# VectorE's normalising, closing and rotary operations placed among the maximum scans of an attention kernel

## The edit

`normalise` and `finish` become generators that stop after each operation. In a unit, the operations that are not scans are drawn one at a time, one ahead of every second scan; what is left when the unit's scans are through follows in a run. Half 1 of the group before is normalised in unit 2 (unit 1 in group 0, as it was) and no longer in unit 9; half 0 in unit 7 and no longer in unit 9. A closing is drawn in the unit after its projection, and a rotary operation in unit 1 or 3 ahead of the first scan, and no longer in unit 0 or 2 behind the last.

```diff
@@ -710,6 +710,7 @@
 TURN_UNIT = 9
 QK_UNIT = {0: 0, 2: 1}
 V_UNIT = {3: 0, 4: 1}
+HALF0_UNIT = 7
 D_UNIT = {5: 0, 6: 1, 7: 2, 8: 3}
 NBUF = 3
 POOL_TERMS = (5,)
@@ -1158,22 +1159,25 @@
                     dve.wait_ge(m3, q + 1)
                     dve.tensor_tensor(m_parts[:, 2], m_rest[:, :, :], m_parts[:, 1], ALU.subtract).then_inc(m_split, 1)
 
-                def normalise(b, g, q, half):
+                def normalise(q, half):
 
                     k = q * 2 + half
+                    blocks = o_turned[:, half].rearrange("p (t d) -> p t d", d=32)
                     dve.wait_ge(o_done, k + 1)
                     dve.transpose(o_turned[:, half], o_sum[:, half]).then_inc(turned_done, 1)
-
-                    blocks = o_turned[:, half].rearrange("p (t d) -> p t d", d=32)
+                    yield
                     dve.wait_ge(turned_done, k + 1)
                     dve.reciprocal(o_inv[:, half], blocks[:, :, HD:HD + 1]).then_inc(inv_done, 1)
+                    yield
                     dve.wait_ge(inv_done, k + 1)
                     dve.tensor_tensor(blocks[:, :, 0:HD], blocks[:, :, 0:HD],
                                       o_inv[:, half].to_broadcast([P, HALF // 32, HD]), ALU.mult).then_inc(scaled_done, 1)
+                    yield
                     if not isinstance(q, int) or q >= 1:
                         dve.wait_ge(o_in[half], q * 64)
                     dve.wait_ge(scaled_done, k + 1)
                     dve.transpose(o_norm[:, half], o_turned[:, half]).then_inc(norm_done, 1)
+                    yield
 
                 def finish(b, j):
 
@@ -1211,26 +1218,38 @@
                             dve.wait_ge(out_sent[1], b * 32)
                         counts, done = plan(first, last, g), 0
                         for u in range(NU):
-                            if not (last and g == NG - 1):
-                                for c in range(done, done + sum(counts[u])):
-                                    reduce(q + 1, c)
-                                done += sum(counts[u])
-                                if u == TURN_UNIT - 1:
-                                    split_max(q + 1)
-                            if u == 0 and not (last and g >= NG - AHEAD):
-                                turn(target(b, g, AHEAD)[2], 0)
-                            if u == 2 and not (last and g >= NG - AHEAD):
-                                turn(target(b, g, AHEAD)[2], 1)
-                            if u == (1 if g == 0 else TURN_UNIT) and not (first and g == 0):
-                                normalise(b, (g - 1) % NG, q - 1, 1)
-                            if u == TURN_UNIT:
-                                normalise(b, g, q, 0)
-                            if u in D_UNIT and g == 0 and not first:
-                                finish(b - 1, D_UNIT[u])
+                            def between():
+                                if u == 1 and not (last and g >= NG - AHEAD):
+                                    turn(target(b, g, AHEAD)[2], 0)
+                                    yield
+                                if u == 3 and not (last and g >= NG - AHEAD):
+                                    turn(target(b, g, AHEAD)[2], 1)
+                                    yield
+                                if u == (1 if g == 0 else 2) and not (first and g == 0):
+                                    yield from normalise(q - 1, 1)
+                                if u - 1 in D_UNIT and g == 0 and not first:
+                                    yield from finish(b - 1, D_UNIT[u - 1])
+                                if u == HALF0_UNIT:
+                                    yield from normalise(q, 0)
+
+                            others, n = between(), 0
+                            find_max = not (last and g == NG - 1)
+                            for c in range(done, done + sum(counts[u]) * find_max):
+                                if n % 2 == 0:
+                                    next(others, None)
+                                reduce(q + 1, c)
+                                n += 1
+                            done += sum(counts[u])
+                            for _ in others:
+                                pass
+                            if find_max and u == TURN_UNIT - 1:
+                                split_max(q + 1)
                 per_batch(dve, body)
-                normalise(B, NG - 1, B * NG - 1, 1)
+                for _ in normalise(B * NG - 1, 1):
+                    pass
                 for j in range(4):
-                    finish(B - 1, j)
+                    for _ in finish(B - 1, j):
+                        pass
 
             @block.tensor
             def _(pe):
```

## The program it belongs to

```python
def apply_rope(x):                       # x: B, S, heads, 16
    x1, x2 = jnp.split(x, 2, axis=-1)
    return x * cos + jnp.concatenate([-x2, x1], axis=-1) * sin

qkv = (xn @ w_qkv).reshape(B, S, 3, 16, 16)
Q, K, V = apply_rope(qkv[:, :, 0]), apply_rope(qkv[:, :, 1]), qkv[:, :, 2]
attn = jnp.einsum('bqhd,bkhd->bhqk', Q, K) * scale
attn = softmax(where(causal, attn, -1e9))
s = jnp.einsum('bhqk,bkhd->bqhd', attn, V).reshape(B, S, dim) @ w_proj + b_proj
out = x + s * silu(ffn(xn))
```

## The kernel as it stood

| | before |
|---|---|
| time, median of 3 executions | 4169.98 us (4159.58 to 4170.26) |
| the profiled execution's span | 4165.4 us |
| granted TensorE clock, mean of the span | 0.943 |
| PE, weight load, DVE, ACT, POOL busy | 86%, 44%, 61%, 48%, 39% |
| chain that ended last, by engine | PE 48%, DVE 9%, issue 7%, ACT 5% |
| chain, maximum scans (line 1143) | 5% of the span |
| maximum scans, whole span | 3072, 1551.3 us busy, 680.2 us idle before them |

### Its profile

One profiled execution on the slowest core, in us unless ns is written; L12 is line 12 of the kernel. 1 busy time (PEld: TensorE's weight loads), 2 busy tenths in 40 slices (PEclk: granted clock), 3 DMA queues, 4 the chain that ended last, 5 costly groups with the idle time before them and its releaser, 6 DMA issues.

```text
span 4165.4 us, 79245 instructions
## 1 busy us (share of the span) xinstructions
PE 3571.0 (86%) x22400; PEld 1846.2 (44%) x22400; DVE 2544.2 (61%) x5861; ACT 1999.9 (48%) x4384; POOL 1604.4 (39%) x1991
## 2 busy tenths in 40 slices
PE   8999999945546999899898898989889898898997
PEld 5555555533322444444444344444444444344443
DVE  3444444432215777677777777777677777677775
ACT  2333333311102656565565655656565565555665
POOL 1111111146645444444454444444443443444431
PEclk9999999967767999999999999999999999999999
DMA  3222222246642232232223222232222222222221
GB/s 111 91 91 91 91 88 88 81 144 147 150 89 66 51 84 65 61 73 57 77 55 80 69 62 74 54 80 65 63 70 56 80 52 79 69 61 73 55 72 45
DMA packets 273933, 323.59 MB, mean 78 GB/s; under 512 B 81520, under 2 KB 198000, under 8 KB 273280
## 3 DMA queue, kind: packets, MB, share of 16 engines
q1 hardware_dynamic: 214112, 219.98, 19.0%
q0 software_dynamic: 54816, 81.91, 8.8%
q10 hardware_dynamic: 4608, 16.78, 1.0%
HBM read 115.44 MB, written 83.92 MB: 48 GB/s over the span
## 4 chain that ended last, share of the span: by engine, by line
PE 48%; DVE 9%; issue 7%; ACT 5%; SPq 1%; ACTq 0%; DVEq 0%; POOL 0%; DMA 0%; POOLq 0%
PE ps_o L1310 14%; PE ps_m L1278 11%; PE ps_s L1297 10%; PE ps_x L1252 5%; DVE mx L1143 5%; ACT probs L1088 3%; PE ps_m L1281 2%; PE ps_s L1300 2%; PE ps_x L1324 2%; PE ps_x L1266 2%; DVE s_d L1184 1%; DVE mx L1148 1%; ACT gate L1062 1%; DVE s_d L1188 1%; ACT L1062 0%
## 5 line engine op out<-in xcount | busy, mean ns | idle before, releaser
L1143 DVE TENSOR_REDUCE mx<-ps_m 128x1 f32<-128x512 f32 (+3 forms) x3072 | 1551.3, 551 | 680.2 <-PE ps_m L1281 464.7
L1088 ACT ACTIVATE probs<-ps_s 128x512 f32<-128x512 f32 (+3 forms) x3072 | 1302.2, 494 | 642.5 <-PE ps_s L1300 467.6
L1297 PE MATMUL ps_s<-qs,ks 99*128 99x512 bf16 (+3 forms) x3072 | 892.4, 337 | 159.8 <-ACT probs L1088 113.9
L1278 PE MATMUL ps_m<-ks,qs 96*128 96x512 bf16 (+3 forms) x3072 | 933.5, 335 | 34.3 <-DVE mx L1143 25.3
L1310 PE MATMUL ps_o<-probs,v 128*32 128x512 f32 (+3 forms) x6144 | 666.4, 506 | 0.1
L1297 PEld LDWEIGHTS ps_s<-qs,ks 99*128 99x128 bf16 x3072 | 287.7, 99 | 653.2 <-ACT probs L1088 381.0
L1278 PEld LDWEIGHTS ps_m<-ks,qs 96*128 96x128 bf16 x3072 | 297.2, 99 | 543.7 <-DVE mx L1143 378.2
L388 PE MATMUL ps_gu<-xnT,w_gu 128*128 128x512 f32 x1024 | 453.9, 599 | 10.9 <-DVE act L314 10.9
L1281 PE MATMUL ps_m<-mask_qk,ident_bf 128*128 128x128 bf16 x2048 | 449.9, 224 | 0.0
L1300 PE MATMUL ps_s<-mask_kq,ident_bf 128*128 128x128 bf16 x2048 | 425.0, 222 | 0.0
L990 POOL DMA_DIRECT2D oT<-o_norm x512 | 244.3, 485 | 271.8 <-DVE o_norm L1176 252.2
(11 more groups left out here) (111 smaller groups left out, 3921.6 us busy)
## 6 DMA issues: line engine op xcount, KB each, us to landing
qs<-part SPq DMA_DIRECT2D x1280, 32.0 KB, 2.0
ks<-part SPq DMA_DIRECT2D x1280, 32.0 KB, 2.0
x_t<-in_L_attn_x_dram SPq DMA_DIRECT2D x32, 512.0 KB, 4.2
table_dram<-xn SPq DMA_DIRECT2D x32, 512.0 KB, 3.0
xnT_dram<-xnT ACTq DMA_DIRECT2D x32, 512.0 KB, 2.8
y_dram<-y_t POOLq DMA_DIRECT2D x32, 512.0 KB, 3.4
e_w_gu<-fn_expert_gate_up_w_dram SPq DMA_DIRECT2D x64, 256.0 KB, 2.9
xT<-xnT_dram SPq DMA_DIRECT2D x32, 512.0 KB, 3.9
```

The lines of the kernel that those rows point to most:

```text
L1088: act.activation(probs[:, u % 2, h, 0:w], ps_s[:, (u * GH + h) % NBUF, 0:w], ACT.Exp, scale=HD ** -0.5).then_inc(p_done, 1)
L1143: dve.tensor_reduce(mx[:, kh, h, qt:qt + 1], ps_m[:, c % NBUF, 0:w], AX_X, ALU.max).then_inc(mx_done, 1)
L1278: last = pe.matmul(ps_m[:, c % NBUF, 0:w], qs[g][0:NT, h, qt * P:(qt + 1) * P], ks[g][0:NT, h, kh * HALF:kh * HALF + w], start=True, stop= ...
L1297: last = pe.matmul(ps_s[:, (u * GH + h) % NBUF, 0:w], ks[g][0:NT + NPART, h, kt * P:(kt + 1) * P], qs[g][0:NT + NPART, h, q0:q0 + w], star ...
```

## A guess before measuring

No engine was taken as full alone: late VectorE scans stop TensorE through three PSUM buffers. 4170 + 100 + 17 - 32 = 4255 us, put at 4250 because slack at ScalarE may take up a little; range 4185 to 4300 us.

## On the chip

Slower: a run takes 3.3% more time than it did.

| | before | after |
|---|---|---|
| time, median of 4 | 4165.02 us (4159.58 to 4170.26) | 4300.70 us (4299.15 to 4306.19) |
| ratio | | 1.033, 95% interval 1.0316 to 1.0345 |
| the profiled execution's span | 4165.4 us | 4299.8 us |
| granted TensorE clock, mean | 0.943 | 0.937 |
| PE, DVE busy | 86%, 61% | 84%, 57% |

The kernel is 135.7 us slower, 0.7 us above the range's upper end. The profile's page of the kernel after: the busy times, the chain that ended last, and the rows of the scans, of their weight loads and of the output projection (busy us, mean ns, idle us before, releaser).

What follows compares the result with a forecast made beforehand.

Steps and rivals of the forecast that it cites:

- TensorE waits for late scans, so VectorE work among the scans costs time, and work in unit 9 was free: Attention stretch: 247.1 us of TensorE's idle time put down to scans; outside group 0, normalisations in unit 9 cost nothing.
- Half of the added 4.16 us in each of 48 groups, 100 us: Both normalisations moved among the scans: half their 4.16 us lengthens each of 48 groups by 2.1 us, adding 100 us.
- VectorE's idle time over units 0 to 8, some 7 us a group: VectorE's gaps among the scans, unevenly spread: 10.8 us a group without a seam of 3.52 us leaves some 7 us.
- Half 0 in group 0, 17 us: In the 16 groups 0, half 0's normalisation adds 2.08 us, half of it counted: 17 us.
- The interleaving in group 0 returns 32 us: Five runs in each of 16 groups 0 were supposed to hold TensorE 0.4 us longer than spread operations: 32 us back.
- The half-1 normalisation of group 0 stops being a run: In group 0, half 1's operations would be spread, as one of five runs supposed to return 0.4 us each.
- The rotary operations and each closing's first operation keep their place in the order: In the instruction order, the rotary operation and each closing's first operation stay where they were; no time was given.

## Afterwards

### Why the prediction named the right side and too small a loss

The change took the kernel from 4165.0 to 4300.7 us. The main causes of the 136 us are two of its moves: half 1 normalised in unit 2, which alone cost 66 us, and the closings spread among the scans, which alone cost 51 us (49 us came back when only they were put back in the changed kernel). Half 0 in unit 7 of group 0 adds 18 us with the closings in runs and 25 us with them spread. Both main moves make TensorE wait for late scans or closings, and a part of their cost comes by its clock.

- *TensorE waits for late scans, so VectorE work among the scans costs time, and work in unit 9 was free.* Right in direction, and it gave the side of the result.
- *Half of the added 4.16 us in each of 48 groups, 100 us.* The mechanism holds, the size does not: with group 0 as before and both halves moved in groups 1 to 3 the kernel took 4233.4 us, 69 us more than before. TensorE's waits for the scans, 25.1 us before, were 47.0 us with half 1 in unit 2 alone. Nor is it an even half. Half 1 in unit 2 alone gave 4225.1 us, a ratio of 1.0156, and the same half in unit 7 gave 4162.7 us, 1.0003. Half 0 in unit 7 of those groups adds little: the kernel with both was 69 us and the one with half 1 alone 66 us above the kernel before measured beside it, and the intervals of their ratios overlap. VectorE's idle time over units 0 to 8, some 7 us a group, was the wrong average: unit 2 had at most a gap of 0.28 us to give.
- *Half 0 in group 0, 17 us.* Near: 18 us with the closings in runs (4251.6 against 4233.4 us), and 25 us with them spread as in the change (4300.7 against 4275.5 us). That half of its work counts was a guess with no row behind it.
- *The interleaving in group 0 returns 32 us.* This is the step that failed, and it failed in sign. That a run holds TensorE 0.4 us longer than spread operations was supposed; no row showed it. Spreading the closings costs 49 to 51 us, so the step was off by some 80 us, more than the whole miss of 51 us (136 against 85, the sum that the prediction worked out before it rounded down); the 100 us that were 69 hid the rest. Before, the multiplication and the addition of a closing, 0.69 us each, ran while TensorE projected the next quarter for 1.99 us: the run was in a shadow. Spread, they stand behind scans whose matmuls come after that projection. VectorE then idles for 1.76 us, does them late, and the next projection waits for the closing behind them: that wait went from 3.8 us over the attention to 34.5 us with the closings alone spread, and to 62.6 us in the whole change, where half 0's operations stand ahead of a closing too. The Trainium skill, in "DVE: scalar operands, raw-bit mode, write accounting and state across instructions", section 5, says that VectorE's queue is a single one, taken in order; the trace agrees, as the multiplication that was ready at 2654.37 us started at 2657.34 us behind the scan.
- *The half-1 normalisation of group 0 stops being a run.* It did not: unit 1 there has two scans, so one place between, and the rotary operation takes it.
- *The rotary operations and each closing's first operation keep their place in the order.* Right for the order. The time of the first one still moved: from the closing of quarter 1 to that of quarter 2 it went from 4.38 to 7.78 us, because more stands ahead of it.

A part of the cost comes by TensorE's clock, which the prediction left out. In the record of the granted clock, TensorE stood at its lower level, 1.2 GHz, for 146 us from 1340 us on before, 227 us after, 215 us with group 0 as before, 200 us with half 1 in unit 2 alone and 145 us with half 1 in unit 7 alone. Behind the longest wait the granted clock of a 4 us stretch was 0.60; TensorE had been busy for 1.01 of the 4 us ahead of it, and the projection took 3.05 us where it took 1.94 at full clock. At half the clock at most half of the time is lost, so the 81 us more bound this part at 41 us, an estimate; over the whole kernel it was not measured apart. In one stretch it could be read: from the second rotary operation of group 0 to the first closing, the same instructions took 17.6 us at full clock and 19.2 us in a batch where it fell. It fell there in 5 of 13 batches before, in all 13 with half 1 in unit 2 alone and in 6 with half 1 in unit 7 alone. By the same bound up to 27 of the 62 us between those two kernels are the clock's; some 27 us are longer stretches next to the moved work, and the rest is open, as is what makes the clock fall more often. The Trainium skill, "TensorE: Matmul & The Clock Gate", Part 1, says that the clock gate follows how busy TensorE has lately been; the trace agrees, with 1.01 us of work in the 4 us ahead of the stretch at 0.60.

### What to carry to other kernels

Price moved work by the unit that it lands in, not by the mean idle time of the stage: the same normalisation of 2.08 us cost 66 us over the kernel in a unit where VectorE had a gap of 0.28 us, and nothing five units later. Not all of that price is paid in the unit itself: here up to about as much again came by the clock of the engine that was made to wait. Before a run of operations is spread, ask what the engine that feeds it does meanwhile: a run behind the release of a buffer may lie in the shadow of the long work which that release starts, and an operation placed behind a wait for something after that work inherits the wait. If operations are drawn by counting slots, count the slots of each unit, since what is left over becomes a run ahead of the next unit's urgent operation.

### What the runs showed of the hardware

Spreading independent operations does make VectorE itself cheaper: a multiplication of 0.68 us started 0.61 us after the scan ahead of it and the scan behind it 0.60 us later, while in a closing's run the starts are some 0.75 us apart. Its busy time fell from 2544.2 to 2460.3 us, 84 us less, in a kernel that took 136 us more; 25 us of the 84 are long instances of two operations that became rare, the closing's addition (56.6 to 43.8 us in total) and the first of `split_max` (34.2 to 21.6 us). The other surprise was that a wait of 3.01 us on TensorE was followed by 4 us at a granted clock of 0.60, in which the projection took 1.1 us longer, and that the same stretch of a batch took 17.6 or 19.2 us in one execution, by whether the clock had fallen in it.
